# Layer 0 of a two-layer cross-attention and expert kernel: order of work inside an attention tile, a norm on GpSimd, the last tile beside the feed-forward

**Profiler page.** One profiled execution on the slowest core, in us unless ns is written; L12 is line 12 of the kernel. 1 busy time (PEld: TensorE's weight loads), 2 busy tenths in 40 slices (PEclk: granted clock), 3 DMA queues, 4 the chain that ended last, 5 costly groups with the idle time before them and its releaser, 6 DMA issues.

```text
span 1652.7 us, 26375 instructions
## 1 busy us (share of the span) xinstructions
PE 1360.6 (82%) x9414; PEld 844.5 (51%) x9415; DVE 903.0 (55%) x1766; ACT 468.4 (28%) x949; POOL 462.6 (28%) x339
## 2 busy tenths in 40 slices
PE   4899999968993999999997688999887416999980
PEld 3466566645662455555554355555554314666650
DVE  3566666628557000000000879999999686555546
ACT  2233333321210222222222133333333102344330
POOL 1000000010002111111111136666665315555540
PEclk9899999958995999999999699999999557999995
DMA  8100000003017000000001700000000501222226
GB/s 275 35 19 18 27 18 18 10 1 122 20 43 244 26 26 22 22 25 25 22 22 53 250 11 20 21 21 18 18 9 1 184 11 35 80 79 76 79 71 192
DMA packets 62536, 93.92 MB, mean 57 GB/s; under 512 B 6688, under 2 KB 43496, under 8 KB 62496
## 3 DMA queue, kind: packets, MB, share of 16 engines
q1 hardware_dynamic: 53184, 67.94, 12.9%
q0 software_dynamic: 9312, 25.44, 5.1%
HBM read 75.72 MB, written 17.63 MB: 56 GB/s over the span
## 4 chain that ended last, share of the span: by engine, by line
PE 65%; DVE 16%; issue 8%; ACT 3%; DMA 3%; POOL 3%; SPq 2%; DVEq 0%; POOLq 0%; ACTq 0%
PE PS L1512 7%; PE PS L1524 7%; PE PS L1673 7%; PE PS L1553 7%; PE PS L1240 4%; DVE head_max L1114 4%; PE PS L1454 3%; PE PS L1292 3%; PE PS L1229 3%; PE PS L1602 3%; PE PS L1313 2%; DVE work L1092 2%; PE PS L1445 2%; PE PS L1306 2%; PE PS L1358 2%
## 5 line engine op out<-in xcount | busy, mean ns | idle before, releaser
L425 POOL TENSOR_TENSOR arena<-arena,head_sum 121x1600 f32<-121x1600 f32 (+1 forms) x48 | 171.4, 3571 | 147.8 <-DVE head_sum L1098 147.8
L355 POOL DMA_INDIRECT work<-tokens,token_of_row x97 | 94.3, 972 | 270.6 <-PE PS L1499 257.8
L756 DVE TENSOR_REDUCE neg_max<-PS 100x2 f32<-100x722 f32 x128 | 116.0, 908 | 71.3 <-PE PS L1292 68.8
L1027 DVE TENSOR_TENSOR work<-work,PS 128x512 f32<-128x512 f32 x32 | 22.0, 688 | 234.4 <-PE PS L1524 234.4
L362 POOL DMA_INDIRECT pairs_y<-work,pair_of_row x97 | 95.8, 988 | 142.9 <-ACT work L586 142.0
L1512 PE MATMUL PS<-arena,work 128*128 x516 | 130.5, 385 | 0.0
L1673 PE MATMUL PS<-arena,work 128*128 x260 | 123.9, 598 | 0.0
L346 POOL TENSOR_TENSOR arena<-arena,consts 128x200 f32<-128x200 f32 x64 | 45.9, 737 | 276.5 <-PE PS L1313 269.8
L1524 PE MATMUL PS<-arena,work 128*128 x256 | 122.3, 599 | 0.0
L1229 PE MATMUL PS<-arena 128*128 128x361 f32 x256 | 96.1, 511 | 28.1 <-DMA arena<-in_ctx_t 27.4
L1553 PE MATMUL PS<-arena,work 128*128 x256 | 115.1, 592 | 0.0
(11 more groups left out here) (220 smaller groups left out, 2489.2 us busy)
## 6 DMA issues: line engine op xcount, KB each, us to landing
arena<-in_L_ffn_w SPq DMA_DIRECT2D x40, 512.0 KB, 8.8
arena<-in_ctx_t SPq DMA_DIRECT2D x32, 361.0 KB, 3.0
arena<-in_L_ffn_wg SPq DMA_DIRECT2D x8, 1024.0 KB, 8.0
arena<-pairs_y SPq DMA_DIRECT2D x8, 800.0 KB
arena<-in_L_ffn_w SPq DMA_DIRECT2D x16, 256.0 KB, 9.1
tokens<-arena SPq DMA_DIRECT2D x8, 400.0 KB
work<-pairs_y SPq DMA_DIRECT2D x16, 200.0 KB
arena<-in_L_xattn_w SPq DMA_DIRECT2D x2, 1024.0 KB, 12.3
```

Source lines behind the costliest of these rows:

```text
L425: nc.gpsimd.tensor_tensor(e, e, r.to_broadcast([kn, H, TQ]), ALU.mult).then_inc(sem("p_done1"), 1)
L756: nc.vector.tensor_reduce(NMX4[0:TQ, 2 * (a % 2):2 * (a % 2) + 2, a // 2], PS[0:TQ, 2 * (a % 2):2 * (a % 2) + 2, 0:NK], axis=AX.X, op=ALU. ...
```

**Timings so far.**

| | before |
|---|---|
| median of three runs | 1652.07 us |
| profiled execution, its own time | 1654.51 us |
| span of that execution | 1652.7 us |
| busy PE / DVE / ACT / POOL | 1360.6 / 903.0 / 468.4 / 462.6 us |
| attention tiles of layer 0, first to last max_transpose | 56.3 to 335.0 us |
| end of the last tile's output product | 362.84 us |
| feed-forward, first transposes to last product | 374.85 to 489.55 us |

**Task.**

```python
Q = (tgt @ wq + bq)...; K = (memory @ wk + bk)...; V = (memory @ wv + bv)...   # 16 heads of 16
attn = softmax(einsum('bhtd,bhsd->bhts', Q, K) * scale)     # 100 x 361 per head
ctx = einsum('bhts,bhsd->bhtd', attn, V)
x = layer_norm(tgt + (ctx @ wo + bo), g1, be1)
ff = relu(x @ w1 + b1) @ w2 + b2                            # 256 -> 1024 -> 256
out = layer_norm(x + ff, g2, be2)
# then: x + tanh(g) * out, a layer norm, top-2 of 8 experts, and layer 1
```

**Modification.**

- Inside a tile, TensorE does the last part of the values of tile b-1 first, then `max_transpose` (into bank 4 in place of bank 7, and without the wait on the keys' evacuation), then `a_round` of tile b+1. VectorE does `max_rows` before `a_max(b+1, 0)` in place of after it.
- GpSimd splits the expert biases in the tile loop (`bias_step`, after the block-diagonal copies of tiles 2 to 5) and normalises tiles 0 to 11 there (`norm1_scale`, `norm1_apply`, a quad at a time). The biases are loaded before the loop, to a place of their own. VectorE normalises only the last quad.
- The last tile's score rounds alternate with the feed-forward of the first quad on TensorE and ScalarE (`hidden`, `hidden_out`, `h_evac`), and VectorE adds its first results (`f_add`) around the last tile's output.
- Several per-layer semaphores become one with a higher count.

```diff
 # SyncE
-            attn_ctx(0)
-            sp.wait_ge(sem("bias_zeroed"), 1)
+            sp.wait_ge(sem("bias_zeroed"), 2)
 ...
+                load(BST[0][...], a["L0_ffn_b3"], "in_br")
+                load(BST[1][...], a["L1_ffn_b1"], "in_br")
 ...
+            attn_ctx(0)
+            sp.wait_ge(sem("wo_added0"), NT)
+            sp.wait_ge(sem("bias_split"), 2)
 # GpSimd
-            with pool.Fori(0, (NT - 2) // 2) as r:
-                for h in range(2):
-                    blockdiag(0, 2 * r + h + 2, h, True)
-            rstd(2)
+            def bias_step(i):
+                pool.wait_ge(sem("qb_done0"), 2 * (i + 3))
 ...
+                if i % 2 == 0:
+                    link(nc.gpsimd.tensor_copy(br, w))
+                    link(nc.gpsimd.tensor_tensor(w, w, br, ALU.subtract))
+                    link(nc.gpsimd.tensor_copy(br[32:64], w[32:64]))
+                else:
+                    link(nc.gpsimd.tensor_copy(br[64:96], w[64:96]))
+                    link(nc.gpsimd.tensor_tensor(w[64:96], w[64:96], br[64:96], ALU.subtract))
+                    nc.gpsimd.tensor_copy(br[64:96], w[64:96]).then_inc(sem("bias_split"), 1)
 ...
+            def norm1_scale(q):
+                pool.wait_ge(sem("bn_done"), NT + QUAD * (q + 1))
 ...
+            def norm1_apply(q):
+                for t in range(q * QUAD, (q + 1) * QUAD):
+                    ins = nc.gpsimd.tensor_scalar(U[0:TQ, t, :], U[0:TQ, t, :], MV[0:TQ, t, 0:1], RS[0:TQ, t:t + 1],
+                                                  ALU.subtract, ALU.mult)
 ...
+            for b in range(2, NT):
+                blockdiag(0, b, b % 2, True)
+                if b == 2:
+                    pool.wait_ge(sem("in_br"), 16 * 18)
+                if b in (2, 3, 4, 5):
+                    bias_step(b - 2)
+                if b % QUAD == 2 and b > 2:
+                    norm1_scale((b - 6) // QUAD)
+                if b % QUAD == 3 and b > 3:
+                    norm1_apply((b - 7) // QUAD)
+            rstd(2, 3 * QUAD, QUAD)
 # VectorE, in a tile
+                max_rows(b)
                 if not last:
                     a_max(b + 1, 0)
-                max_rows(b)
-                if not last:
                     a_max(b + 1, 1)
 # VectorE, behind the last tile
+            f_add(0)
+            dve.wait_ge(sem("f_evac"), 1)
             wo_add0(NT - 1, 1)
-            norm(2 * NT, 2, U, BC[2], BC[3])
+            for t in range(1, QUAD):
+                f_add(t)
+            dve.wait_ge(sem("bn_done"), 2 * NT + QUAD)
+            variance(3 * QUAD, QUAD)
+            dve.wait_ge(sem("ln_rstd"), 2)
+            apply(3, U, BC[2], BC[3])
 ...
-            for br, o, n in ((BR0, 0, 3 * F0 + D), (BR1, 2048, 2 * F1 + D)):
-                three_parts(br[0:96], wk(o, n)[0:96])
 # TensorE, in a tile
-                if not last:
-                    a_round(b + 1, 1 - par, 0)
-                max_transpose(b, last)
                 if not first:
                     values0(b - 1, 1 - par, 2)
-                s_round(b, par, 0, first, last)
+                max_transpose(b)
+                a_round(b + 1, 1 - par, 0)
+                s_round(b, par, 0, first, False)
 # TensorE, last tile
+            values0(b - 1, 0, 2)
+            pe.wait_ge(sem("v_evac0"), 3 * NT)
+            max_transpose(b)
+            transposes(1, U, "ln1_pool", lambda g: g + 1, [0], 0, 2)
+            pe.wait_ge(sem("in_ffw"), 32)
+            for h in range(6):
 ...
+                s_round(b, 1, h, False, True)
 ...
+                hidden(0, h)
 ...
+            values0(b, 1, 2)
+            hidden(0, 6)
+            c_transpose(b)
+            hidden(0, 7)
+            at_transpose(b)
+            hidden_out(0, 0)
+            pe.wait_ge(sem("wo_evac0"), NT - 1)
+            wo_proj(0, b, 1)
+            for j in range(1, QUAD):
+                hidden_out(0, j)
```

More of the change, by code:

```diff
@@ L155, in build @@
         IDB = AR[:, A_PT + 328:A_PT + 392].bitcast(BF16)
+        BST = [ar(A_W1 - 1872, 3 * F0 + D), wk(3200, 2 * F1 + D)]
         NRES, CRC = ar(A_PT + 392, H), ar(A_PT + 408, H)
@@ L248, in attn_ctx @@
                         ctx_tile(2 * r + h + 2, h, f"in_ct{h}" + ("" if l == 0 else "b"))
-            attn_ctx(0)
-            sp.wait_ge(sem("bias_zeroed"), 1)
+            sp.wait_ge(sem("bias_zeroed"), 2)
             for q in range(3):
                 for i, n in enumerate(["b1", "b2", "bg"]):
[L256 to L259, removed]
+                    load(BST[0][32 * q:32 * q + E0, i * F0:(i + 1) * F0], a["L0_ffn_" + n], "in_br")
+                load(BST[0][32 * q:32 * q + E0, 3 * F0:3 * F0 + D], a["L0_ffn_b3"], "in_br")
+                load(BST[1][32 * q:32 * q + E1, 0:2 * F1], a["L1_ffn_b1"], "in_br")
+                load(BST[1][32 * q:32 * q + E1, 2 * F1:2 * F1 + D], a["L1_ffn_b2"], "in_br")
+            attn_ctx(0)
+            sp.wait_ge(sem("wo_added0"), NT)
+            sp.wait_ge(sem("bias_split"), 2)
             assert PRE0 == 2 and 2 * W0 + 1024 <= A_W1 and 4 * W0 >= A_W4 and 5 * W0 + 1024 <= A_QT
@@ L268, in _ @@
             expert0(5, [0])
-            tokens_out(0, U, "ln_out", lambda q: 2 * NQ + 2 * (q + 1), range(NQ - 1))
+            tokens_out(0, U, "ln_out", lambda q: NQ + 1 + 2 * (q + 1), range(NQ - 1))
             sp.wait_ge(sem("ff_added"), NT)
@@ L274, in _ @@
             expert0(5, [1, 2, 3])
-            tokens_out(0, U, "ln_out", lambda q: 2 * NQ + 2 * (q + 1), [NQ - 1])
-            sp.wait_ge(sem("ln_out"), 4 * NQ)
+            tokens_out(0, U, "ln_out", lambda q: NQ + 1 + 2 * (q + 1), [NQ - 1])
+            sp.wait_ge(sem("ln_out"), 3 * NQ + 1)
             expert0(3, [2])
-            sp.wait_ge(sem("logit_done0"), 1)
+            sp.wait_ge(sem("logit_done"), 1)
             expert0(E0 - 2)
@@ L328, in _ @@
             nc.gpsimd.memset(ONB, 1.0).then_inc(sem("onb_ready"), 1)
+            for v in BST:
+                nc.gpsimd.memset(v[0:96], 0.0).then_inc(sem("bias_zeroed"), 1)
             pool.wait_ge(sem("in_const"), 16)
@@ L381, in tile_codes @@
             def tile_codes(l, top, nb):
-                pool.wait_ge(sem(f"block_code{l}"), 1)
+                pool.wait_ge(sem("block_code"), l + 1)
                 _, pb, eq = pair_codes(l, top, nb)
@@ L399, in _ @@
             first_blockdiags(0)
-            with pool.Fori(0, (NT - 2) // 2) as r:
-                for h in range(2):
-                    blockdiag(0, 2 * r + h + 2, h, True)
-            rstd(2)
+            link = Chain(pool, sem("pool_chain"))
+            def bias_step(i):
+                pool.wait_ge(sem("qb_done0"), 2 * (i + 3))
+                br, w = (BR0, BST[0]) if i < 2 else (BR1, BST[1])
+                br, w = br[0:96], w[0:96]
+                if i % 2 == 0:
[6 more added lines that the diff above has]
+                    nc.gpsimd.tensor_copy(br[64:96], w[64:96]).then_inc(sem("bias_split"), 1)
+                    pool.wait_ge(sem("bias_split"), i // 2 + 1)
@@ new lines, in norm1_scale @@
+            def norm1_scale(q):
+                pool.wait_ge(sem("bn_done"), NT + QUAD * (q + 1))
+                t0 = q * QUAD
+                st = ST6[0:TQ, t0:t0 + QUAD]
+                me, mo, m2e, m2o = (st[:, :, c] for c in (1, 4, 2, 5))
+                mean, dif, rs = MV[0:TQ, t0:t0 + QUAD, 0], MV[0:TQ, t0:t0 + QUAD, 1], RS[0:TQ, t0:t0 + QUAD]
+                link(nc.gpsimd.tensor_tensor(mean, me, mo, ALU.add))
+                link(nc.gpsimd.tensor_scalar(mean, mean, 0.5, None, ALU.mult))
+                link(nc.gpsimd.tensor_tensor(dif, me, mo, ALU.subtract))
+                link(nc.gpsimd.tensor_tensor(dif, dif, dif, ALU.mult))
+                link(nc.gpsimd.tensor_scalar(dif, dif, 0.25, None, ALU.mult))
+                link(nc.gpsimd.tensor_tensor(rs, m2e, m2o, ALU.add))
+                link(nc.gpsimd.tensor_scalar(rs, rs, 1.0 / D, EPS, ALU.mult, ALU.add))
+                link(nc.gpsimd.tensor_tensor(rs, rs, dif, ALU.add))
+                link(nc.gpsimd.tensor_tensor(rs, rs, CST[0:TQ, C_HALF:C_HALF + 1].to_broadcast([TQ, QUAD]), ALU.pow))
@@ new lines, in norm1_apply @@
+            def norm1_apply(q):
+                for t in range(q * QUAD, (q + 1) * QUAD):
+                    ins = nc.gpsimd.tensor_scalar(U[0:TQ, t, :], U[0:TQ, t, :], MV[0:TQ, t, 0:1], RS[0:TQ, t:t + 1],
+                                                  ALU.subtract, ALU.mult)
+                link(ins)
+                v = U[0:TQ, q * QUAD:(q + 1) * QUAD, :]
+                link(nc.gpsimd.tensor_tensor(v, v, BC[2][0:TQ].unsqueeze(1).to_broadcast([TQ, QUAD, D]), ALU.mult))
+                nc.gpsimd.tensor_tensor(v, v, BC[3][0:TQ].unsqueeze(1).to_broadcast([TQ, QUAD, D]), ALU.add).then_inc(
+                    sem("ln1_pool"), 1)
@@ L518, in c_evac, with attn0 @@
                 nc.scalar.activation(CSB, PS[:, 6, 0:N4], ACT.Identity).then_inc(sem("c_evac0"), 1)
-            def attn0(b, par, first, last, k_next):
+            def attn0(b, par, first, k_next):
```

(202 more changed lines are left out.)

11 lines of the change are left out of this document (5 added, 6 removed).

**Forecast.** TensorE was taken to bound the tile loop and, in the new order, the stretch behind it. Some 4 us from the loop and 33 from that stretch made 1652 less 37, so 1615 us, range 1604 to 1630.

**After the run.** Faster: a run takes 1.2% less time than it did.

The changed kernel takes 1631.62 us (median of four runs, 1630.09 to 1634.92) against 1651.72 us of the kernel before on the same chip; the ratio is 0.9878, 95% interval 0.9849 to 0.9906. It is faster by 20 us, where 37 were forecast.

A forecast was written before the change was run, and what follows sets the result against it.

The forecast's parts named there:

- The stretch behind the loop: Last tile to second quad, 73.2 us before: TensorE becomes the limit at 40 us, which saves 33 us.
- The quads behind it: Three later feed-forward quads: 27 us each; a microsecond may return where VectorE's last-quad norms meet the second quad's adds.
- The order inside a tile: Tile loop: 1.5 us of waits per tile, a new wait of about a microsecond, 0.3 saved; some 4 us over 15 tiles.
- GpSimd's work in the loop: Tile loop: GpSimd's new work should fit between the block-diagonal copies, a few microseconds in a tile of 18.6.
- The strongest way to the other side: Ten tiles: slow GpSimd makes Q copies late, holding TensorE 6 us each; costs 60 against 37, near 1675 us; slower: 0.03.

**Why the prediction was wrong.**

The prediction was 1615 us with a range of 1604 to 1630, and the kernel took 1631.62. The direction was right; the forecast gain of 37 us was nearly twice the measured 20.

**Main cause of the outcome.** The gain is the stretch from the last attention tile to the second quad of the feed-forward, 73.2 us before and 39.2 after. With that tile and the first quad run one after the other it is 55.0 us, and that kernel took 1650.2 us, practically the time before. So 15.9 us come from the interleave, about 10.6 of them because the same products run at a higher granted clock (1.00 in place of 0.75) and 5.3 because TensorE waits less. The other 18.2 us lie almost all (17.7) behind the last tile's output product, where VectorE's norm and bias split had held TensorE up. Almost half of the gain was given back in the first five tiles of the loop, which became 15.9 us longer because of the bias split on GpSimd: with the split started 0.8 us later, behind VectorE's parting of the row maxima, and nothing else changed, the kernel took 1616.8 us, 1.8 us from the forecast.

**The stretch behind the loop: right in its length, with the clock left out.** 40 us were forecast from the durations of hidden products, output products and the last tile's own work; it took 39.2. But the prediction saw TensorE often idle in the last tile. In the kernel before TensorE was busy there for 24.0 of 27.8 us, at about half its full clock (window of that tile: us, busy time of PE, PEld, DVE, ACT and POOL, granted clock, DMA share, GB/s):

```profile
335.05:362.87 27.82, 24.03 (x209) 16.31 (x209) 3.22 (x9) 6.71 (x10) 0.00 (x0) 0.52 0.01 1
```

The durations that the prediction took from the loop hold at full clock. The interleaved stretch got it, 1.00; why it would was not worked out, and that part of the hit is luck. The quads behind it were said to stay at 27 us each with a microsecond of stall where VectorE's norm of the last quad meets the second quad's adds; they took 82.6 us together in place of 81.3.

**The order inside a tile: right in kind, a little small.** The prediction gave back 0.3 us per tile, since a wait for the first row maximum would replace the two old ones. That wait is there, 15.9 us in 15 times, and the steady tile went from 18.6 to 18.08 us, so the gain is about 0.5. With the old order put back in the changed kernel the steady tile took 18.46 us.

**GpSimd's work in the loop: the step that failed.** The prediction put the split and the norm between the block-diagonal copies, counted a few microseconds in a tile of 18.6, and gave them no term in its sum. GpSimd did fit: its split took about 7 us in each of two tiles and 3.3 in each of the next two, and no wait of TensorE in the loop ends on GpSimd. What was not asked is what VectorE does in the meantime. The split starts right behind the copies of Q, and just then VectorE parts the row maxima, in four operations of about 0.2 us that read and write SBUF only. A GpSimd cast or two-input operation beside them held such an operation until its own end: 0.19 us became 3.43, and TensorE waited up to 4.4 us for the parted maxima. The Trainium skill, "GPSIMD Engine Reference", section "Key points", says that GpSimd shares its SBUF interfaces with VectorE, and that it contends with instructions of VectorE with two SBUF inputs or in a mode that uses two ports. The trace agrees for those with two SBUF inputs (1.69 and 3.43 us); it also shows a cast in SBUF held, at 1.57 us in the first tile, and does not show in which mode that cast ran. It does not agree for every GpSimd operation: beside one with a scalar operand, in the norm, VectorE's two-input operations kept their 0.19 us.

The trace of the kernel before already had a sign of it. The first operation of the parting stands there beside GpSimd's copies of Q and ends with them; in the last tile, where GpSimd makes no copies, the same operation is short (timeline: start, us, engine, line, operation):

```profile
203.74 1.00 POOL L346 TENSOR_TENSOR arena<-arena,consts 128x200 f32<-128x200 f32 x2 [17.59 <-PE PS L1313]
204.34 0.43 DVE L765 CAST arena<-neg_max 100x16 bf16<-100x16 f32 x1
...
334.15 0.19 DVE L765 CAST arena<-neg_max 100x16 bf16<-100x16 f32 x1
```

There the operation is about 0.2 us longer; the longer GpSimd operations of the split made others 0.7 to 3.2 us longer.

**From 9 us of waiting to 18 us of time.** TensorE's idle time in the five tiles is 9.0 us above that of the kernel whose split starts 0.8 us later. Its busy time is 8.7 us above too, for the same matmuls. The longest wait lasts 4.4 us, until the transpose at 99.43. Within it, at 97 us, the granted clock falls to 0.50, the lower level of 1.2 GHz, and stays there until 107 us, behind the wait; in the same tile of the kernel with the later split it is 1.00. A stall on the critical engine cost about twice its length here.

**The strongest way to the other side** was the right engine with the wrong mechanism: it had GpSimd too slow to deliver the copies of Q, where GpSimd delivered them in time and its operations held up VectorE.

**What to carry to other kernels.**

When work moves to GpSimd, a free slot on GpSimd is not enough: look up which VectorE operations work in SBUF during that slot, and whether one of them is on the path that TensorE waits for. If so, start the GpSimd work behind that operation; here one more semaphore wait was worth 15 us of a total of 1632. In the trace before, an operation that is longer beside GpSimd than elsewhere gives such a hold away (0.43 against 0.19 us here). And price a stall of TensorE with the clock behind it, which in this kernel doubled it.

**What the runs showed of the hardware.**

Not every GpSimd operation holds VectorE. In the changed kernel the norm's first step runs exactly beside the parting of the maxima, and the parting keeps its pace, as it does beside the same step in the two later quads (timeline, same columns as above):

```profile
182.27 4.85 POOL L440 TENSOR_SCALAR arena<-arena,mean_var,rstd 100x256 f32<-100x256 f32 x4
182.36 0.19 DVE L833 TENSOR_TENSOR arena<-neg_max,arena 100x16 f32<-100x16 f32 x1
182.59 0.27 DVE L834 CAST arena<-arena 100x16 bf16<-100x16 f32 x1
182.89 0.19 DVE L835 TENSOR_TENSOR arena<-arena 100x16 bf16<-100x16 f32 x1
```

A TENSOR_SCALAR of GpSimd with 1.2 us per instruction left two operations of 0.19 us at 0.19 (the cast between them took 0.27); its CAST (1.67 us) and its TENSOR_TENSOR (3.59 us) did not. Why the kinds differ was not tried. And the operation that is held is not slowed in proportion: it is held to the end of the other one, however small it is. One that had begun before GpSimd's was not held: L834 began at 95.72 us, GpSimd's TENSOR_TENSOR at 95.74, and L834 took 0.19.
